# A square root on ScalarE taken as the exponential of half a logarithm, with one table set for the pass

## The chip, the cores and the metric

The kernel runs on one core of one Trainium2 chip. The metric is device time in microseconds (us) of one execution, as the median of several runs; lower is better. Engines are named as the profile names them: PE (TensorE matmuls; PEld its weight loads), DVE (VectorE), ACT (ScalarE), POOL (GpSimd) and SP (SyncE, which starts DMAs). Each engine works through its own list of instructions in order and waits for the others through semaphores.

## The reference, cut to what matters

Four graph layers, each followed by a layer norm, over 3125 nodes of 64 features and 103125 edges sorted by target. The change lies in the first layer, an attention in hyperbolic space. Per edge it needs a distance:

```python
def log_map_zero(x, c=C):
    norm = jnp.maximum(jnp.linalg.norm(x, axis=-1, keepdims=True), MIN_NORM)
    t = jnp.clip(np.sqrt(c) * norm, MIN_NORM, 1.0 - 1e-05)
    return jnp.arctanh(t) * x / t
...
diff = mobius_add(h_hyper[src], -h_hyper[dst])
diff_t = log_map_zero(diff)
av = attn_vec[etype]
score = leaky_relu(jnp.einsum('ed,ehd->eh', diff_t, av))
m = jax.ops.segment_max(score, dst, num_segments=N)
ex = jnp.exp(score - m[dst])
```

So three functions of ScalarE's tables occur for each edge: a root (for t), a logarithm (arctanh(t) is half of log(1 + t) minus log(1 - t)), and an exponential (the softmax).

## The kernel before, in words

`prepare` and `tables` lay out the edges and build a table of messages in DRAM (up to about 255 us). `attention`, called the pass here, handles the edges. `graph_layers` does the other three layers at the end.

The pass has 864 columns of 128 edges. A step `t` takes four columns: 216 steps. A block `b` is eight steps, so 32 columns: 27 blocks. The name `ph` is the step's place in its block of eight, 0 to 7. The order of work on each engine is written out by hand, one loop over `t` per engine:

- POOL gathers the source rows of a step by four indirect DMAs (L863) into a ring of 16 steps.
- PE turns the one-hot matrices of the targets (L877), multiplies them by node data (L886), adds up weighted messages by target (`sums`, L896), and counts edges between nodes (L913, L916).
- ACT copies the turned one-hots (`ohT`, L1003) and a widened one-hot (`oh32`, L1008) for PE, a small column (L969), and empties the count bank (`empty_bank`, L961), which PE needs before it counts again.
- DVE makes one-hots (L1038, L1060, L1062), products and their sums (L1048, L1051), weighs the messages by the exponentials (L1083) and adds PE's sums to the result (L1072).

Once a block there is a chain for the distances and the softmax. At `ph` 0 DVE computes the squared distance `w["m"]` for the 32 columns (L1103 to L1126) and signals `square_ready`. ACT takes its root into `w["t"]` (L972), signals `root_ready`, empties the count bank once, and waits for `t_ready`. DVE, after it has weighed one step, added sums and made the one-hots of counts, clips `w["t"]` (L1134) and signals `t_ready`. Then ACT takes the two logarithms of 1 + t and 1 - t (L981, L982), after which it goes on to `ohT` and `oh32` of that step. DVE forms the score (L1148 to L1160). At `ph` 1 to 3 the running maximum of the scores is found in scans on DVE, with small transposes on PE. At `ph` 4 ACT takes two exponentials (L992 on a 1x4 tile and L996 on 128x128); DVE first needs them at `ph` 5.

ScalarE evaluates a function from a table set that has to be loaded. In the compiled program an ACT_TABLE_LOAD stands ahead of the Sqrt of L972, one ahead of the Ln of L981 and one ahead of the Exp of L992: three a block, 81 in the pass. Copies and casts need none.

The weighing of messages runs 13 steps behind the distances (`LAG`), so after the last products the pass drains for some 45 us with less and less in flight.

Of the kernel before, what the change touches and what calls it, by code (L numbers as in the profile page):

```python
# [10 lines left out]
ALU = mybir.AluOpType  # L11
ACT = mybir.ActivationFunctionType
# [736 lines left out]
def rounds_of(t):  # L749

    return range(t * PER // BS, (t + 1) * PER // BS) if 0 <= t < STEPS else range(0)


def attention(nc, g):
# [5 lines left out]
    with Scope(nc, "att") as s:  # L760
# [6 lines left out]
        w = {n: s.sb(f"w_{n}", [P, BLOCK]) for n in ("u", "a", "m", "den", "inv", "b", "t", "poly", "rt", "lg", "l1", "l2")}  # L767
# [19 lines left out]
        cinT, scale = aux[:, P:P + 2], aux[:, P + 8:P + 8 + H]  # L787
# [5 lines left out]
            s.sem(n) for n in ("primed", "static_loaded", "oh_ready", "turned_ready", "ohT_ready", "oh32_ready", "xd_ready",  # L793
                               "qd_ready", "products", "val_ready", "part_ready", "part_taken", "hot_ready",
                               "counted", "evacuated", "flushed", "block_loaded", "block_done"))
        (math, square_ready, root_ready, t_ready, logs_ready, score_ready, scoreT_ready, ends_ready, endsT_ready, sources_ready,
         chain_ready, cinT_ready, cin_ready, low_ready, back_ready, ex_ready, rise_ready, factor_ready, minus_ready, scale_ready,
         scaled) = (
            s.sem(n) for n in ("math", "square_ready", "root_ready", "t_ready", "logs_ready", "score_ready", "scoreT_ready",
                               "ends_ready", "endsT_ready", "sources_ready", "chain_ready", "cinT_ready", "cin_ready",  # L800
                               "low_ready", "back_ready", "ex_ready", "rise_ready", "factor_ready", "minus_ready",
                               "scale_ready", "scaled"))
# [4 lines left out]
        def phase(t):  # L807

            b = t // BS - 1
            return (b, t % BS) if 0 <= b < BLOCKS else (None, None)  # L810
# [6 lines left out]
        def tab_values(engine, b, a, n, top):  # L817
            return nc.values_load_multi_w_load_instructions(
                tab[0:1, b % 2, a:a + n], engines=[engine], min_val=0, max_val=top,
                skip_runtime_bounds_check_because="from one item to the next the window goes up by at most one")[1]  # L820
# [134 lines left out]
        @block.scalar  # L955
        def _(act):
            def empty_bank(r, at):
                act.wait_ge(counted, r + 1)
                if r % FLUSH == 0 and r >= 2 * FLUSH:
                    act.wait_ge(flushed, 16 * (r // FLUSH - 1))  # L960
                act.copy(windows[:, bass.ds(at, BANKW)], cnt[r % 2][:, 0:BANKW]).then_inc(evacuated, 1)  # L961

            act.wait_ge(primed, 1)
            for t in range(-2, LAST):
                u, p, rounds = t + 2, t - LAG, rounds_of(t - 1)
                b, ph = phase(t)
                if 0 <= t < STEPS:
                    act.wait_ge(xd_ready, t + 1)
                    act.copy(qd[:, t // BS % 2, t % BS * S:(t % BS + 1) * S], xd[t % 2][:, :, SQ]).then_inc(qd_ready, 1)  # L969
                if ph == 0:  # L970
                    act.wait_ge(square_ready, b + 1)
                    act.activation(w["t"][:], w["m"][:], ACT.Sqrt).then_inc(root_ready, 1)  # L972
                if rounds:
                    r = rounds[0]
                    if r % PER == 0:
                        act.wait_ge(block_loaded, LOADS * (r // PER + 1))
                    at = tab_values(mybir.EngineType.Activation, r // PER, EVAC + r % PER, len(rounds), 2 * BUF - BANKW)
                    empty_bank(r, at[0])
                if ph == 0:
                    act.wait_ge(t_ready, b + 1)  # L980
                    act.activation(w["l1"][:], w["t"][:], ACT.Ln, bias=g.one[:])  # L981
                    act.activation(w["l2"][:], w["t"][:], ACT.Ln, bias=g.one[:], scale=-1.0).then_inc(logs_ready, 1)  # L982
                if ph == 2:
                    act.wait_ge(endsT_ready, b + 1)
                    act.copy(fsrc[:, :, 1:BLOCK], fends[:, :, 0:BLOCK - 1]).then_inc(sources_ready, 1)
                    act.copy(bsrc[:, :, 0:BLOCK - 1], bends[:, :, 1:BLOCK]).then_inc(sources_ready, 1)
                if ph == 3:
                    act.wait_ge(cinT_ready, b + 1)
                    act.copy(cin[:], cinT).then_inc(cin_ready, 1)
                if ph == 4:  # L990
                    act.wait_ge(rise_ready, b + 1)
                    act.activation(factor[:], rise[:], ACT.Exp, scale=-1.0 / 9).then_inc(factor_ready, 1)  # L992
                    act.wait_ge(back_ready, b + 1)
                    if b >= 2:
                        act.wait_ge(val_ready, BS * (b - 1))
                    act.activation(ex[:, b % 2], back.rearrange("p (h c) -> p h c", h=H), ACT.Exp, scale=1.0 / 9).then_inc(ex_ready, 1)  # L996
                    act.wait_ge(factor_ready, b + 1)
                    act.activation(factor[:], factor[:], ACT.Copy, bias=-1.0).then_inc(minus_ready, 1)
                if u < STEPS:
                    act.wait_ge(turned_ready, u + 1)  # L1000
                    if u >= 2:
                        act.wait_ge(xd_ready, u - 1)
                    act.copy(ohT[:, u % 2], turned[:, 0:S, :]).then_inc(ohT_ready, 1)  # L1003
                if 0 <= p < STEPS:
                    act.wait_ge(oh_ready, p // 2 + 1)
                    if p >= 2:
                        act.wait_ge(part_ready, 2 * (p - 1))
                    act.copy(oh32[:, p % 2], oh[:, p % OHS].rearrange("p n j -> p j n")).then_inc(oh32_ready, 1)  # L1008
                for r in rounds[1:2]:
                    empty_bank(r, at[1])  # L1010

        @block.vector
        def _(dve):
# [9 lines left out]
            n = [0]  # L1023

            def m(ins):

                n[0] += 1
                ins.then_inc(math, 1)
                return n[0]
# [65 lines left out]
            def distances(b):  # L1095

                half = slice(b % 2 * BS, (b % 2 + 1) * BS)
                G, Q = gram[:], qd[:, b % 2]
                p = ring[:, half].rearrange("p s j c -> p (s j) c")[:, :, SQ]
                psrc = ring[:, half].rearrange("p s j c -> p (s j) c")[:, :, PS:CF].rearrange("p c h -> p h c")  # L1100
                dve.wait_ge(products, 2 * BS * (b + 1))
                dve.wait_ge(qd_ready, BS * (b + 1))
                gr = m(dve.tensor_reduce(G, red[:, :, 0:GROUPS - H], X, ALU.add))  # L1103
                u = m(dve.tensor_tensor(w["u"][:], p, Q, ALU.mult))
                s0 = m(dve.tensor_tensor(w["m"][:], p, Q, ALU.add))
                after(u)
                den = m(dve.scalar_tensor_tensor(w["den"][:], G, 1.0, w["u"][:], ALU.add, ALU.add))
                a = m(dve.scalar_tensor_tensor(w["a"][:], G, 1.0, Q, ALU.add, ALU.add))
                after(den)
                low_den = m(dve.tensor_scalar(w["inv"][:], w["den"][:], 1e-10, None, ALU.max))  # L1110
                s1 = m(dve.tensor_tensor(w["m"][:], w["m"][:], G, ALU.add))
                after(low_den)
                inv = m(dve.reciprocal(w["inv"][:], w["inv"][:]))
                after(s1)
                s2 = m(dve.tensor_tensor(w["m"][:], w["m"][:], w["den"][:], ALU.mult))
                after(inv)
                a2 = m(dve.tensor_tensor(w["a"][:], w["a"][:], w["inv"][:], ALU.mult))
                after(s2)
                s3 = m(dve.tensor_tensor(w["m"][:], w["m"][:], w["inv"][:], ALU.mult))
                b2 = m(dve.scalar_tensor_tensor(w["b"][:], p, 1.0, w["inv"][:], ALU.subtract, ALU.mult))  # L1120
                after(s3)
                s4 = m(dve.tensor_tensor(w["m"][:], w["m"][:], w["inv"][:], ALU.mult))
                after(a2)
                m(dve.tensor_tensor(z[:], psrc, w["a"][:].unsqueeze(1).to_broadcast([P, H, BLOCK]), ALU.mult))
                after(s4)
                dve.tensor_scalar(w["m"][:], w["m"][:], 1e-20, 1.0, ALU.max, ALU.min).then_inc(square_ready, 1)  # L1126
                after(b2)
                return m(dve.tensor_tensor(z2[:], red[:, :, GROUPS - H:GROUPS].rearrange("p c h -> p h c"),
                                           w["b"][:].unsqueeze(1).to_broadcast([P, H, BLOCK]), ALU.mult))
# [66 lines left out]
            for t in range(-3, LAST):  # L1196
                b, ph = phase(t)
# [563 lines left out]
```

## Time and profile before

| | |
|---|---|
| median of 3 runs | 1801.71 us (1795.4 to 1806.41) |
| the profiled execution, its own time | 1809.14 us |
| its span | 1807.2 us |
| busy in the span: DVE | 1486.8 us (82%) |
| PE | 1328.3 us (73%) |
| POOL | 1027.6 us (57%) |
| ACT | 858.2 us (47%) |
| mean granted TensorE clock | 0.896 of full |

The profile is of one execution. The span runs from the first instruction to the last. The share of an engine that was busy says little by itself; what counts is which engine had no idle time in a stretch, and, where it had, who ended its wait. The granted clock is what the chip allowed TensorE, 1.00 being full speed.

### The profile page before, as it was taken

How to read it: one execution, taken by the hardware profiler on the slowest of the kernel's cores; microseconds unless marked ns; L12 is line 12 of the kernel's file. 1: busy time of each engine (PE TensorE's matmuls, PEld its weight loads, DVE VectorE, ACT ScalarE, POOL GpSimd, SP SyncE). 2: the span in 40 equal slices, each digit the busy share in tenths (PEclk: the TensorE clock that was granted, in tenths of full speed). 3: DMA queues.
4: the chain of work that ended last, by engine and by line, in shares of the span. 5: the costliest groups of instructions: out<-in, count | busy, mean ns of one | idle time of the engine just before them, and what ended most of it. 6: DMA issues, size and time to landing. Idle time of an engine off the chain costs nothing. (4 is left out here: it accounts for less than half of the span.)

```text
span 1807.2 us, 33910 instructions
## 1 busy us (share of the span) xinstructions
PE 1328.3 (73%) x9910; PEld 1076.4 (60%) x9917; DVE 1486.8 (82%) x3361; ACT 858.2 (47%) x1704; POOL 1027.6 (57%) x1124
## 2 busy tenths in 40 slices
PE   2354526787887787887877777777777777688987
PEld 1122215666666666666666666666666664278977
DVE  6467755799999999999899999999999978845555
ACT  3765643454445545544455554445555443213540
POOL 1164347777777777777777777777777730000000
PEclk9687865699989999999899999999999978989989
DMA  4265566655566566565656566666666642900000
GB/s 106 13 238 209 240 264 172 176 172 172 173 176 173 176 174 177 172 175 169 175 165 176 173 177 174 176 177 173 181 180 175 176 97 96 371 1 2 2 2 19
DMA packets 95725, 279.91 MB, mean 155 GB/s; under 512 B 33626, under 2 KB 37695, under 8 KB 90870
## 3 DMA queue, kind: packets, MB, share of 16 engines
q0 software_dynamic: 56640, 165.84, 34.3%
q1 hardware_dynamic: 34786, 110.86, 16.2%
q10 hardware_dynamic: 4128, 1.05, 0.4%
q8 instruction: 93, 1.52, 0.3%
q14 instruction: 78, 0.64, 0.1%
HBM read 192.96 MB, written 84.71 MB: 154 GB/s over the span
## 5 line engine op out<-in xcount | busy, mean ns | idle before, releaser
L863 POOL DMA_INDIRECT att_ring<-message_table,l_msg_col x864 | 931.8, 1078 | 277.5 <-issue 260.3
L896 PE MATMUL att_part<-att_val,att_oh 128*128 128x265 f32 x1728 | 500.4, 438 | 184.6 <-ACT att_oh L1008 145.6
L896 PEld LDWEIGHTS att_part<-att_val,att_oh 128*128 128x128 f32 x1728 | 345.8, 210 | 278.8 <-ACT att_oh L1008 197.9
L961 ACT CAST att_windows<-att_cnt 128x500 f32 x405 | 232.5, 574 | 581.7 <-PE att_cnt L916 571.0
L886 PE MATMUL att_xd<-l_node,att_ohT 128*128 x1728 | 249.0, 289 | 32.3 <-issue 26.5
L1083 DVE TENSOR_TENSOR att_val<-att_ring,att_ex 128x1056 f32<-128x1056 f32 x216 | 269.7, 1249 | 0.9
L886 PEld LDWEIGHTS att_xd<-l_node,att_ohT 128*128 128x128 f32 x1728 | 221.7, 201 | 40.3 <-issue 40.1
L916 PE MATMUL att_cnt<-att_cell_h,att_lane_h 128*128 128x100 bf16 x1620 | 221.3, 268 | 0.0
L1072 DVE TENSOR_TENSOR g_sums<-g_sums,att_part 128x265 f32 x432 | 183.2, 424 | 39.9 <-PE att_part L896 26.8
L916 PEld LDWEIGHTS att_cnt<-att_cell_h,att_lane_h 128*128 128x128 bf16 x1620 | 145.5, 116 | 34.6 <-issue 9.4
L1008 ACT CAST att_oh<-att_oh 128x512 f32<-128x512 bf16 x216 | 142.8, 662 | 11.1 <-PE att_part L896 11.1
L1048 DVE TENSOR_TENSOR att_prod<-att_xd,att_ring 128x384 f32<-128x384 f32 x216 | 118.5, 549 | 31.9 <-DMA att_ring<-message_table,l_msg_col 28.3
L1060 DVE TENSOR_TENSOR att_lane_h<-g_count,l_from_col 128x512 bf16<-128x512 bf16 (+1 forms) x216 | 140.7, 651 | 0.0
L599 PE MATMUL tab_pm<-l0t_wp,l0t_xT 128*128 128x512 bf16 x293 | 89.6, 462 | 69.2 <-PEq L107 26.0
L1003 ACT CAST att_ohT<-att_turned 128x512 f32<-128x512 bf16 x216 | 125.7, 582 | 23.4 <-PE att_turned L877 23.4
L1051 DVE TENSOR_REDUCE att_red<-att_prod 128x48 f32<-128x384 f32 x216 | 119.5, 553 | 7.4
L1062 DVE TENSOR_TENSOR att_cell_h<-g_count,l_cell_col 128x400 bf16<-128x400 bf16 (+1 forms) x216 | 116.7, 541 | 0.0
L877 PE MATMUL att_turned<-g_ident_b,att_oh 128*128 128x128 bf16 x864 | 89.9, 229 | 28.0 <-DVE att_oh L1038 27.2
L599 PEld LDWEIGHTS tab_pm<-l0t_wp,l0t_xT 128*128 128x128 bf16 x300 | 33.0, 115 | 120.2 <-issue 94.4
L913 PE MATMUL att_cnt<-att_windows,g_ident_h 128*128 x405 | 86.9, 215 | 17.2 <-ACT att_windows L961 16.9
L1366 PE MATMUL tail_acc<-g_sums,tail_matrix 128*128 128x128 f16 x1250 | 91.7, 237 | 8.9 <-DVE g_sums L1594 8.7
L1366 PEld LDWEIGHTS tail_acc<-g_sums,tail_matrix 128*128 128x128 f16 x1250 | 88.9, 158 | 11.4 <-DVE g_sums L1594 6.5
(354 smaller groups left out, 1808.2 us busy)
## 6 DMA issues: line engine op xcount, KB each, us to landing
matrix<-att_windows SPq DMA_DIRECT2D x81, 525.0 KB
message_table<-tab_row SPq DMA_DIRECT2D x25, 1476.0 KB, 6.1
tail_matrix<-matrix SPq DMA_DIRECT2D x8, 1950.0 KB, 17.2
att_ring<-message_table,l_msg_col POOLq DMA_INDIRECT x864, 3.5
tail_matrix<-matrix SPq DMA_DIRECT2D x2, 1975.0 KB, 27.6
att_brk<-breaks SPq DMA_DIRECT2D x27, 64.5 KB
rows<-prep_f SPq DMA_DIRECT2D x2, 816.0 KB
prep_w<-in_L_gnn_rel_weight ACTq DMA_DIRECT2D x2, 512.0 KB, 6.9
```

Of the source, the lines that this page charges most:

```text
L599: mm = pe.matmul(pm[hf % 3][:, q * 8:(q + 1) * 8, :].rearrange("p a d -> p (a d)"), g.xT[:, i, part, :], g.wp[:, k, cols], start=(k == 0), ...
L863: pool.indirect_dma_start(out=ring[:, t % RING, j, :], out_offset=None, in_=g.msg_dram[:, :], in_offset=bass.IndirectOffsetOnAxis(ap=g.msg ...
L886: m = pe.matmul(xd[u % 2][:, j, 0:NODE], ohT[:, u % 2, j, :], g.node[:, bass.ds(at[j // 2], 1), :].rearrange("p a d -> p (a d)"), start=Tr ...
L896: m = pe.matmul(part[j][:, 0:OUTC], oh32[:, p % 2, 2 * j + h, :], val[:, p % 2, 2 * j + h, :], start=(h == 0), stop=(h == 1))
L916: m = pe.matmul(cnt[r % 2][:, bass.ds(at[j], CELLS)], lane_h[:, slot[0], slot[1], :, j], cell_h[:, slot[0], slot[1], :, j], start=False, s ...
L961: act.copy(windows[:, bass.ds(at, BANKW)], cnt[r % 2][:, 0:BANKW]).then_inc(evacuated, 1)
L1003: act.copy(ohT[:, u % 2], turned[:, 0:S, :]).then_inc(ohT_ready, 1)
L1008: act.copy(oh32[:, p % 2], oh[:, p % OHS].rearrange("p n j -> p j n")).then_inc(oh32_ready, 1)
L1060: dve.tensor_tensor(lane_h[:, t % 2, 0:n], g.count4[:].unsqueeze(1).to_broadcast([P, n, P, STEP]), of_items(g.from_col).to_broadcast([P, n ...
L1072: dve.tensor_tensor(to, to, part[j][:, 0:OUTC], ALU.add).then_inc(part_taken, 1)
L1083: dve.tensor_tensor(val[:, p % 2, :, 0:MSG].rearrange("p j (h c) -> p j h c", h=H), ring[:, p % RING, :, MSG0:ROW].rearrange("p j (h c) -> ...
L1366: mm = pe.matmul(acc[q.no % 2][:, k].rearrange("p b d -> p (b d)"), matrix[:, j * P:(j + 1) * P, i], parts[q.layer % 2][:, i].rearrange("p ...
```

## The change

ACT loads the table set `natural_log_exp_and_others`, which holds both Ln and Exp, once ahead of the pass. At `ph` 0 the root is no longer an ACT Sqrt: ACT takes Ln of the squared distance into `w["l1"]`, signals a new semaphore `log_ready`, waits for it itself, and takes Exp of half of that into `w["t"]`. The lower clip of the squared distance goes from 1e-20 to 1e-19.

```diff
+            act.preload_act_table_set("natural_log_exp_and_others")
             act.wait_ge(primed, 1)
             for t in range(-2, LAST):
...
                 if ph == 0:
                     act.wait_ge(square_ready, b + 1)
-                    act.activation(w["t"][:], w["m"][:], ACT.Sqrt).then_inc(root_ready, 1)
+                    act.activation(w["l1"][:], w["m"][:], ACT.Ln).then_inc(log_ready, 1)
+                    act.wait_ge(log_ready, b + 1)
+                    act.activation(w["t"][:], w["l1"][:], ACT.Exp, scale=0.5).then_inc(root_ready, 1)
...
-                dve.tensor_scalar(w["m"][:], w["m"][:], 1e-20, 1.0, ALU.max, ALU.min).then_inc(square_ready, 1)
+                dve.tensor_scalar(w["m"][:], w["m"][:], 1e-19, 1.0, ALU.max, ALU.min).then_inc(square_ready, 1)
```

The order of instructions on ACT at `ph` 0 of the first block, before (`att_w_m` is the squared distance, `att_w_t` its root, `att_w_l` a logarithm, `att_windows` the counts):

```order
L969 COPY att_qd<-att_xd 128x4
L972 ACT_TABLE_LOAD
L972 ACTIVATE att_w_t<-att_w_m 128x32
L818 TENSOR_LOAD att_tab
L961 ISA
L961 COPY att_windows<-att_cnt 128x500
L981 ACT_TABLE_LOAD
L981 ACTIVATE att_w_l<-att_w_t,g_one 128x32
L982 ACTIVATE att_w_l<-att_w_t,g_one 128x32
```

The same place after the change (line numbers are up by one to three):

```order
L970 COPY att_qd<-att_xd 128x4
L973 ACTIVATE att_w_l<-att_w_m 128x32
L975 ACTIVATE att_w_t<-att_w_l 128x32
L818 TENSOR_LOAD att_tab
L961 ISA
L961 COPY att_windows<-att_cnt 128x500
L984 ACTIVATE att_w_l<-att_w_t,g_one 128x32
L985 ACTIVATE att_w_l<-att_w_t,g_one 128x32
```

Both table loads are gone there and one activation is added; the third load, at `ph` 4, is gone too. Over the whole program the compiled list of ACT holds 115 table loads before and 35 after: 81 in the pass become one, ahead of its first instruction, and the 34 outside the pass stay. The lists of DVE, PE, POOL and SP hold the same instructions in the same order.

## Rows read from the trace of the kernel before

**Rows 1.** The page's busy times: engine, us, share of span, instructions.
```profile
PE 1328.3 (73%) x9910; PEld 1076.4 (60%) x9917; DVE 1486.8 (82%) x3361; ACT 858.2 (47%) x1704; POOL 1027.6 (57%) x1124
```

**Rows 2.** Windows, stretch 370 to 1480 us: length, then busy by engine, clock, DMA.
```profile
370.00:1480.00 1110.00, 880.72 (x6021) 739.15 (x6021) 1048.19 (x2502) 554.25 (x1252) 849.54 (x785) 0.94 0.60 172
```

**Rows 3.** Groups of ACT: operation, count, busy us, mean ns, idle before.
```profile
L972 ACT ACT_TABLE_LOAD x27 | 34.6, 1283 | 0.5
...
L992 ACT ACT_TABLE_LOAD x27 | 34.6, 1283 | 0.5
...
L981 ACT ACTIVATE att_w_l<-att_w_t,g_one 128x32 f32<-128x32 f32 x27 | 8.7, 321 | 0.7 <-DVE att_w_t L1134 0.3
...
L972 ACT ACTIVATE att_w_t<-att_w_m 128x32 f32<-128x32 f32 x27 | 6.2, 229 | 20.1 <-DVE att_w_m L1126 20.0
```

**Rows 4.** Waits of DVE, 370 to 1480 us: total us, times, longest.
```profile
DVE g_sums L1072 <- PE att_part L896: 21.2, 40, 3.3
DVE g_sums L1072 <- issue: 9.8, 16, 1.2
DVE att_oh L1038 <- ACT att_oh L1008: 6.8, 11, 1.2
```

**Rows 5.** Timeline, `ph` 0 of one block: start, duration, instruction, idle before.
```profile
900.88 1.28 ACT L972 ACT_TABLE_LOAD   x1
...
902.65 0.23 ACT L972 ACTIVATE att_w_t<-att_w_m 128x32 f32<-128x32 f32 x1 [0.50 <-DVE att_w_m L1126]
...
903.79 0.58 ACT L961 CAST att_windows<-att_cnt 128x500 f32 x1 [0.91 <-PE att_cnt L916]
...
904.39 1.28 ACT L981 ACT_TABLE_LOAD   x1
...
905.28 0.29 DVE L1134 TENSOR_SCALAR att_w_t<-att_w_t 128x32 f32<-128x32 f32 x1
...
905.68 0.32 ACT L981 ACTIVATE att_w_l<-att_w_t,g_one 128x32 f32<-128x32 f32 x1
```

**Rows 6.** Timeline, `ph` 4 of that block and the start of `ph` 5.
```profile
925.53 0.58 ACT L961 CAST att_windows<-att_cnt 128x500 f32 x1 [2.45 <-PE att_cnt L916]
...
926.12 1.28 ACT L992 ACT_TABLE_LOAD   x1
...
927.42 0.20 ACT L992 ACTIVATE att_factor<-att_rise 1x4 f32<-1x4 f32 x1
...
928.95 2.06 PE L896 MATMUL att_part<-att_val,att_oh 128*128 128x265 f32 x8 [0.86 <-ACT att_oh L1008]
```

**Rows 7.** Timeline, DVE's one-hots at the start of `ph` 5 of another block.
```profile
702.23 0.69 DVE L1038 TENSOR_TENSOR att_oh<-g_count,l_lane_col 128x1024 bf16<-128x1024 bf16 x1 [1.25 <-ACT att_oh L1008]
```

**Rows 8.** Timeline, PE's next work at the start of `ph` 6 of one block.
```profile
660.46 0.49 PE L928 MATMUL att_aux<-att_factor,att_oh 1*128 1x4 f32 x2 [1.12 <-issue]
```

**Rows 9.** Timeline, the drain after the last products.
```profile
1484.94 0.17 DVE L1134 TENSOR_SCALAR att_w_t<-att_w_t 128x32 f32<-128x32 f32 x1
...
1486.88 0.32 ACT L981 ACTIVATE att_w_l<-att_w_t,g_one 128x32 f32<-128x32 f32 x1
...
1487.44 0.19 DVE L1148 TENSOR_TENSOR att_w_lg<-att_w_l 128x32 f32<-128x32 f32 x1 [1.63 <-ACT att_w_l L982]
...
1501.45 0.28 ACT L996 ACTIVATE att_ex<-att_aux 128x128 f32<-128x128 f32 x1 [0.74 <-PE att_aux L947]
```

**Rows 10.** Timeline, the first ACT instruction of the pass.
```profile
268.99 0.59 ACT L1003 CAST att_ohT<-att_turned 128x512 f32<-128x512 bf16 x1 [18.02 <-PE att_turned L877]
```

**Rows 11.** Windows, one block each; columns as in Rows 2.
```profile
900.30:944.00 43.70, 34.34 (x245) 28.72 (x245) 42.47 (x102) 22.82 (x52) 31.83 (x30) 1.00 0.57 167
944.00:988.00 44.00, 34.81 (x245) 29.64 (x245) 42.52 (x103) 22.53 (x52) 34.25 (x33) 0.96 0.61 176
...
1209.50:1255.20 45.70, 36.52 (x245) 30.66 (x245) 42.70 (x102) 22.44 (x52) 35.64 (x34) 0.93 0.61 175
```

**Rows 12.** Timeline, PE's sums at the start of `ph` 1.
```profile
951.00 3.55 PE L896 MATMUL att_part<-att_val,att_oh 128*128 128x265 f32 x8 [2.03 <-ACT att_oh L1008]
```

More of the change, by code:

```diff
@@ L795, in attention @@
                                "counted", "evacuated", "flushed", "block_loaded", "block_done"))
-        (math, square_ready, root_ready, t_ready, logs_ready, score_ready, scoreT_ready, ends_ready, endsT_ready, sources_ready,
+        (math, square_ready, log_ready, root_ready, t_ready, logs_ready, score_ready, scoreT_ready, ends_ready, endsT_ready, sources_ready,
          chain_ready, cinT_ready, cin_ready, low_ready, back_ready, ex_ready, rise_ready, factor_ready, minus_ready, scale_ready,
          scaled) = (
-            s.sem(n) for n in ("math", "square_ready", "root_ready", "t_ready", "logs_ready", "score_ready", "scoreT_ready",
+            s.sem(n) for n in ("math", "square_ready", "log_ready", "root_ready", "t_ready", "logs_ready", "score_ready", "scoreT_ready",
                                "ends_ready", "endsT_ready", "sources_ready", "chain_ready", "cinT_ready", "cin_ready",
```

## The prediction

> **What bounds the kernel now.** I read the busy times of the page first. DVE leads with 1486.8 us of the 1807.2 us span, ACT has 858.2 us [rows 1]. That is an average over three stages, so I took the windows next, for the steady part of the pass. In the 1110 us from 370 to 1480 DVE is busy 1048.19 us, PE 880.72, POOL 849.54, and ACT only 554.25 [rows 2]. DVE is at 94%: the pass can't get shorter there by more than DVE's idle time, 1110 - 1048.19 = 61.8 us, unless DVE's own work shrinks, and this change leaves DVE's instructions as they are. The reader is to see from the start that ACT, the engine the change relieves, is idle half of the time.
>
> The groups of ACT give what is removed: three kinds of table load (the one at L981 has the same figures as the two shown), 27 each, 1283 ns each, 34.6 us a kind [rows 3], so 103.8 us in all. What that is worth depends on what ACT, and after it DVE, waits for at those three places. DVE's waits are the third view: 21.2 us for PE's sums, 9.8 us for nothing that the profile shows, and 6.8 us in 11 waits for ACT's `oh32` copy [rows 4]. Only the last kind names ACT. The timeline of single blocks is the fourth view, and it decides.
>
> **The Sqrt's load (`ph` 0): nothing.** The load starts at 900.88, well ahead of its data, and is over at 902.16. ACT then still idles 0.50 us for DVE's squared distance [rows 5]. All 27 Sqrt activations together have 20.1 us of idle time ahead of them, ended by DVE [rows 3]. The load is covered by that wait; taking it away lengthens the wait.
>
> **The added Exp and wait: nothing on the path.** One Sqrt of 229 ns becomes an Ln and an Exp. The nearest row for Ln on this shape is 321 ns, for Exp the 229 ns of the Sqrt [rows 3]. Between the two ACT waits for its own semaphore. No row shows that handover; I bound it by 0 and by 0.2 us (the length of one such small instruction) and take 0.1. The root comes 0.32 + 0.1 + 0.23 - 0.23 = 0.42 us later: 903.3 instead of 902.88. DVE touches it at 905.28 [rows 5], 2 us later. Behind the root in ACT's list is the emptying of a count bank, which waits 0.91 us for PE until 903.79 [rows 5], so 0.5 us of cover is left for what PE needs. Without that cover it would cost at most 0.42 x 27 = 11 us.
>
> **The Ln's load (`ph` 0): nearly nothing.** ACT finishes the bank at 904.37 and loads until 905.67. But the Ln also needs DVE's clipped root, which is done at 905.28 + 0.29 = 905.57; the Ln starts at 905.68 [rows 5]. So 1.28 us of load buy 0.1 us here (0.03 to 0.25 in most blocks; one block around 855 us has 0.8). What follows, `ohT`, `oh32` and then PE's sums, comes that much earlier, but in this stretch DVE is busy with the series and the scores and waits for neither. I take 0. The bounds are 0 and 27 x 0.15 = 4 us.
>
> **The Exp's load (`ph` 4): 3.5 us.** Here ACT has all its data: the bank is done at 926.11, the load follows at 926.12, the Exp at 927.42 [rows 6]. The full 1.28 us is on ACT's path in all 27 blocks, 34.6 us, and `ohT`, `oh32` and PE's next sums wait behind it: PE idles 0.86 us [rows 6]. But DVE adds those sums much later. DVE notices only where its one-hot at `ph` 5 waits for `oh32`: in five blocks, the longest by 1.25 us [rows 7], the others by 0.98, 0.59, 0.42 and 0.22. That makes 3.5 of the 6.8 us [rows 4]; the other waits on `oh32` are at `ph` 7, far from a load. Each of the five is shorter than 1.28, so each can go whole. The knock-on through PE is unknown: sums that begin up to 0.86 us earlier could shorten DVE's later waits for PE, 21.2 us in all [rows 4], of which about 14 us lie in `ph` 5 to 7. PE, however, begins its sums of `ph` 6 and 7 about 1.1 us after its previous work in nearly every block, with no releaser in the profile [rows 8], so something other than ACT holds it there. Bounds 0 and 14, I take 0, nearest to the fact that the gap in `ph` 6 and 7 has nothing to do with ACT.
>
> **The drain: 1.3 us.** After the last products nothing covers. The clipped root is done at 1485.11, the Ln starts at 1486.88, and DVE then waits 1.63 us for it [rows 9]; 1.28 of that is the load. The exponential's load there is covered: ACT idles 0.74 us for PE before L996 [rows 9]. Here a page speaks: the Trainium skill, "ScalarE: Activation LUTs", section "What ACT_TABLE_LOAD costs", puts a switch of sets at 1283 ns plus a drain of 1380 ns, about 2.66 us. This trace agrees with the first figure and not with the second: bank end 926.11 to Exp 927.42 is 1.31 us [rows 6]. By the page's price the drain term would be 2.7 us instead of 1.3, and nothing else would change, since the waits at `ph` 5 are shorter than either.
>
> **The new load ahead of the pass: nothing.** ACT idles 18.02 us before its first instruction there [rows 10], which covers 1.28 us.
>
> **Sum.** 3.5 + 1.3 = 4.8, so about 5 us off. Against the profiled execution, 1809.1 - 5 = 1804; that execution lies 7.4 us above the median of the runs, 1801.7. Against the median: 1797.
>
> **The rivals.**
>
> *TensorE keeps its full clock more often (faster).* DVE is busy 42.5 to 42.8 us in every block, yet blocks take 43.7 us where the granted clock is 1.00, 44.0 at 0.96 and 45.7 at 0.93 [rows 11]. The clock thus decides most of the spread. In about 20 of the 24 steady blocks the eight sums of `ph` 1 run near the 1.2 GHz level, 3.55 us against 2.03 to 2.06 at 2.4 GHz, after 2.03 us in which PE waited for ACT [rows 12]. The change shortens that wait by 0.1 to 0.2 us and PE's wait at `ph` 5 by up to 0.86. The Trainium skill ("TensorE: Matmul & The Clock Gate", Part 1) says that the clock follows how busy PE has been; the trace has the slow stretches behind PE's longest idle times, which fits. If the slow stretches of `ph` 1 went, it is 20 x 0.4 = 8 us more, 1789. If all 24 blocks (1081 us) took 43.7, it is 33 us, 1764. Against it: the 2 us wait at `ph` 1 is set by DVE's clipped root and stays above 1.8 us. Chance 0.17, of which 0.13 below 1784.
>
> *The clock falls more often (slower).* Same mechanism, other sign. Six of the 24 steady blocks have slow sums in `ph` 6 and take 1.6 us or more above the common 44.1. With the load gone PE does the sums of `ph` 5 earlier and then idles longer ahead of `ph` 6, where it waits anyway. If half of the other 18 blocks got the slow stretch, it is 9 x 1.6 = 14 us more, near 1811; all of them, 29 us more, 1826. It decides the sign from four such blocks on (6 us). Chance 0.08, of which 0.04 above 1820.
>
> *The root comes too late (slower).* If the handover between Ln and Exp were 2 us and not 0.1, DVE would wait at the clip: beyond 2.0 us of slack every 0.1 us costs 2.7 us; the bank would be late from 0.5 us on. At 1 us of handover PE's counts start 0.8 us late at `ph` 0, at most 22 us, 1819. No such gap between small ACT instructions is in the timeline. Chance 0.02.
>
> *Nothing changes.* A load might be put back ahead of some function; but one load is left in the pass's list. Then 1802. Taken with small effects that eat the 5 us: 0.08.
>
> **The numbers.** Forecast as worked out, give or take 6 us: 0.65. The rest is above. A change of 1% (18 us) is what I call telling from none. Faster than 1784: 0.14. Slower than 1820: 0.04. Within: 0.82. The range from 1782 to 1806 leaves out about 0.1 on each side: below, the strong form of the clock rival; above, the slower ones. It takes in the bounds of the Ln's load and of PE's knock-on, 4 + 14 us.
>
> **What would show it.** In the profile after: one table load in the pass and 104 us less of them; ACT's busy time 858 - 104 + 9 + about 1 (one load) = 764. The idle time ahead of ACT's first Ln of a block, where the Sqrt stood, grows to some 45 us. DVE's busy time stays within 2 us of 1486.8. Its waits for `oh32` fall from 6.8 to about 3.3 us. PE's gap ahead of `ph` 5 shrinks from 0.7 or 0.86 us to about 0.5, and L1148 in the drain waits about 0.3 us. The granted clock in the steady part is near 0.94; if it is 0.97 or more, the first rival has happened, and at 0.91 or less the second. Wrong would be: DVE's waits for PE well below 21 us at an unchanged clock (then the knock-on through PE was worth more than 0), or a wait at L1134.

## The result

| | before | changed |
|---|---|---|
| median, 20 runs each | 1800.18 us (1794.4 to 1813.16) | 1810.92 us (1801.2 to 1818.47) |
| ratio, 95% interval | | 1.0056 [1.0038, 1.0074] |
| the profiled execution | 1809.14 us, span 1807.2 | 1804.05 us, span 1802.3 |

The kernel became 0.56% slower where 0.3% faster was forecast. The two profiled executions say the opposite: that of the changed kernel is 5.1 us the shorter, and at 1804.05 us it lies where the prediction put it. That is luck: the first happened to be a long execution of its kernel and the second a short one. A second set of the changed kernel, with 12 runs against 23, gave 1.0033 [1.0004, 1.0062].

### The profile page after: what moved, and what is told of

Its sections match the earlier page's. It is cut to its first block and busy times, and to the rows that moved or that the text cites. A ratio compares the mean times of both kernels' runs of the same rounds, so it can differ in the third digit from the quotient of the medians.

```text
span 1802.3 us, 33857 instructions
## 1 busy us (share of the span) xinstructions
PE 1327.0 (74%) x9910; PEld 1074.7 (60%) x9917; DVE 1485.0 (82%) x3361; ACT 762.4 (42%) x1651; POOL 1033.8 (57%) x1124
## 3 DMA queue, kind: packets, MB, share of 16 engines
q0 software_dynamic: 56640, 165.84, 34.6%
## 5 line engine op out<-in xcount | busy, mean ns | idle before, releaser
L896 PE MATMUL att_part<-att_val,att_oh 128*128 128x265 f32 x1728 | 493.4, 433 | 169.9 <-ACT att_oh L1011 106.9
L896 PEld LDWEIGHTS att_part<-att_val,att_oh 128*128 128x128 f32 x1728 | 342.0, 208 | 261.7 <-ACT att_oh L1011 156.7
L886 PE MATMUL att_xd<-l_node,att_ohT 128*128 x1728 | 248.8, 289 | 43.0 <-ACT att_ohT L1006 24.9
L1051 DVE TENSOR_TENSOR att_prod<-att_xd,att_ring 128x384 f32<-128x384 f32 x216 | 118.5, 549 | 36.5 <-DMA att_ring<-message_table,l_msg_col 32.8
L877 PE MATMUL att_turned<-g_ident_b,att_oh 128*128 128x128 bf16 x864 | 90.7, 230 | 28.0 <-DVE att_oh L1041 27.2
```

The costliest lines, as they stand in the source:

```text
L886: m = pe.matmul(xd[u % 2][:, j, 0:NODE], ohT[:, u % 2, j, :], g.node[:, bass.ds(at[j // 2], 1), :].rearrange("p a d -> p (a d)"), start=Tr ...
L896: m = pe.matmul(part[j][:, 0:OUTC], oh32[:, p % 2, 2 * j + h, :], val[:, p % 2, 2 * j + h, :], start=(h == 0), stop=(h == 1))
```

## The profile after

The page's busy times, to be set beside [rows 1]:

```profile
PE 1327.0 (74%) x9910; PEld 1074.7 (60%) x9917; DVE 1485.0 (82%) x3361; ACT 762.4 (42%) x1651; POOL 1033.8 (57%) x1124
```

The window of the steady part, as in [rows 2], and DVE's waits in it, as in [rows 4]:

```profile
370.00:1480.00 1110.00, 882.60 (x6033) 740.30 (x6031) 1049.45 (x2514) 467.30 (x1204) 855.15 (x785) 0.94 0.61 172
```
```profile
DVE g_sums L1075 <- PE att_part L896: 19.9, 37, 3.2
DVE g_sums L1075 <- issue: 7.1, 11, 1.1
DVE att_prod L1051 <- DMA att_ring<-message_table,l_msg_col: 5.9, 6, 2.5
DVE att_oh L1041 <- ACT att_oh L1011: 4.1, 8, 0.8
```

ACT lost 95.8 us of work and DVE's busy time moved by 1.8 us. DVE's wait for `oh32` fell from 6.8 to 4.1 us, but a second profile of the same changed kernel (e1 below) has 6.2:

```profile
DVE att_oh L1041 <- ACT att_oh L1011: 6.2, 10, 0.8
```

The five waits at `ph` 5 that the prediction counted are gone in both profiles. Others have come at `ph` 3, 0.2 to 0.8 us each, 1.6 us together in the first profile and 2.6 in the second. The groups of ACT, as in [rows 3]:

```profile
L984 ACT ACTIVATE att_w_l<-att_w_t,g_one 128x32 f32<-128x32 f32 x27 | 8.7, 321 | 27.4 <-DVE att_w_t L1137 27.4
...
L975 ACT ACTIVATE att_w_t<-att_w_l 128x32 f32<-128x32 f32 x27 | 6.2, 230 | 0.9
L973 ACT ACTIVATE att_w_l<-att_w_m 128x32 f32<-128x32 f32 x27 | 6.2, 229 | 56.3 <-DVE att_w_m L1129 56.3
...
L963 ACT ACT_TABLE_LOAD x1 | 1.3, 1283 | 12.2 <-PEq L107 12.2
```

The loads are gone and idle time stands in their place: 56.3 us ahead of the Ln where the Sqrt had 20.1, and 27.4 us ahead of the logarithms where there had been 0.7. The timeline of `ph` 0, as in [rows 5], and PE's sums after it, as in [rows 12]:

```profile
890.23 0.23 ACT L973 ACTIVATE att_w_l<-att_w_m 128x32 f32<-128x32 f32 x1 [1.74 <-DVE att_w_m L1129]
...
890.50 0.23 ACT L975 ACTIVATE att_w_t<-att_w_l 128x32 f32<-128x32 f32 x1
...
891.42 0.57 ACT L961 CAST att_windows<-att_cnt 128x500 f32 x1 [0.70 <-PE att_cnt L916]
...
892.86 0.18 DVE L1137 TENSOR_SCALAR att_w_t<-att_w_t 128x32 f32<-128x32 f32 x1
...
893.07 0.32 ACT L984 ACTIVATE att_w_l<-att_w_t,g_one 128x32 f32<-128x32 f32 x1 [1.07 <-DVE att_w_t L1137]
...
894.68 2.73 PE L896 MATMUL att_part<-att_val,att_oh 128*128 128x265 f32 x7 [1.78 <-ACT att_oh L1011]
```

The handover from Ln to Exp costs 0.04 us (890.46 to 890.50). The root is there at 890.73, 2.1 us before DVE touches it. The Ln starts 0.03 us after the clipped root, and PE's wait is 1.78 us here, 1.86 in the median of the 23 steady blocks (the third block to the 25th), where it was 2.04. In the drain DVE waits 0.19 us for the logarithms instead of 1.63 [rows 9]:

```profile
1481.17 0.20 DVE L1151 TENSOR_TENSOR att_w_lg<-att_w_l 128x32 f32<-128x32 f32 x1 [0.19 <-ACT att_w_l L985]
```

So each local effect on ACT came as worked out. What differs between blocks is TensorE's clock. Three blocks of the changed kernel, columns as in [rows 11]:

```profile
1252.21:1295.38 43.17, 33.75 (x245) 28.62 (x245) 42.34 (x102) 19.13 (x50) 33.72 (x32) 1.00 0.60 175
1159.13:1207.63 48.50, 39.53 (x244) 32.20 (x244) 42.95 (x102) 18.64 (x49) 38.14 (x35) 0.86 0.59 168
1339.49:1383.58 44.09, 34.92 (x245) 29.67 (x245) 42.44 (x102) 19.06 (x50) 34.34 (x33) 0.96 0.62 177
```

The same work takes 43.2 us or 48.5 us. PE's sums in the block of 48.5 us, the longest of the 23, one row a step from `ph` 0 to 7:

```profile
1160.19 2.03 PE L896 MATMUL att_part<-att_val,att_oh 128*128 128x265 f32 x8 [1.13 <-issue]
1165.97 2.06 PE L896 MATMUL att_part<-att_val,att_oh 128*128 128x265 f32 x8 [1.71 <-ACT att_oh L1011]
1171.37 3.32 PE L896 MATMUL att_part<-att_val,att_oh 128*128 128x265 f32 x8 [0.38 <-DVE g_sums L1075]
1177.80 2.03 PE L896 MATMUL att_part<-att_val,att_oh 128*128 128x265 f32 x8 [0.73 <-ACT att_oh L1011]
1182.92 2.03 PE L896 MATMUL att_part<-att_val,att_oh 128*128 128x265 f32 x8 [0.47 <-issue]
1188.59 3.47 PE L896 MATMUL att_part<-att_val,att_oh 128*128 128x265 f32 x8 [0.59 <-issue]
...
1195.44 3.55 PE L896 MATMUL att_part<-att_val,att_oh 128*128 128x265 f32 x8
1202.38 3.59 PE L896 MATMUL att_part<-att_val,att_oh 128*128 128x265 f32 x8 [1.12 <-ACT att_oh L1011]
```

The reader is to see that the sums of `ph` 1 ran at full clock there (2.06 us after a wait of 1.71), and those of `ph` 2, 5, 6 and 7 near half clock. In the kernel before 17 of the 23 blocks had half-clock sums at `ph` 1, as in [rows 12]; here 12 have.

**What such a stretch costs depends on its place.** I took the 23 steady blocks of nine profiles of kernels without fills (before, changed, and e1, e3, e5 to e8, e11 below), 207 blocks, and sorted them by which sums took over 2.9 us (3.1 at `ph` 6). In 35 of them DVE also waited for a gather, which lengthens a block whatever the clock does. The table has the other 172, with the mean time from one block's first distance instruction to the next:

| half-clock sums in the block | blocks | mean us |
|---|---|---|
| none | 21 | 43.39 |
| `ph` 1 alone | 70 | 44.17 |
| `ph` 4 alone | 9 | 44.34 |
| `ph` 2 alone | 8 | 44.65 |
| `ph` 5 alone | 5 | 45.37 |
| `ph` 1 and 6 | 32 | 45.84 |
| `ph` 5 and 6 | 4 | 46.97 |
| other | 23 | |

At `ph` 1 a stretch goes with 0.8 us more, at `ph` 4 with 1.0, at `ph` 2 with 1.3, at `ph` 5 with 2.0, and at `ph` 6 with 1.7 on top of `ph` 1. I put the low price at `ph` 1 down to the series and the scores, which keep DVE busy there; no run tests that. A least-squares fit to all 207 blocks, with one price for each place and one for each microsecond that DVE waited for a gather, says about the same: 0.65, 1.16, 0.86, 1.61, 1.67 and 1.01 us at `ph` 1, 2, 4, 5, 6 and 7, and 0.3 us a block left over.

## The experiments

Ratios are to the kernel before, with 95% intervals. "Wait" is PE's median idle time ahead of its sums of `ph` 1 in the one profile of each kernel; the two counts are of half-clock sums in its 23 steady blocks; "clock" is the mean granted clock over the timed runs of the kernel. Each ratio is to runs of the kernel before on the same chip, but the groups ran on different chips: e1 to e4 on one, e5 to e8 and e12 to e15 on another, e9 to e11 on a third. Of the first set of the changed kernel the chip is not on record, and its second set, e1, is from the first of these.

| kernel | ratio | wait, us | at `ph` 1 | elsewhere | clock |
|---|---|---|---|---|---|
| before | 1 | 2.04 | 17 | 11 | 0.8986 |
| changed | 1.0056 [1.0038, 1.0074] | 1.86 | 12 | 17 | 0.8953 |
| e1 changed, again | 1.0033 [1.0004, 1.0062] | 1.86 | 12 | 15 | 0.8941 |
| e2 late load, Sqrt | 1.0170 [1.0132, 1.0208] | 3.18 | 16 | 25 | 0.8783 |
| e3 load at `ph` 4 | 1.0022 [1.0001, 1.0043] | 1.87 | 16 | 16 | 0.8947 |
| e4 `ph` 0 loads, one late | 1.0191 [1.0152, 1.0230] | 3.19 | 16 | 23 | 0.8768 |
| e5 Exp load gone | 0.9990 [0.9967, 1.0013] | 2.06 | 19 | 5 | 0.8988 |
| e6 both `ph` 0 loads | 0.9993 [0.9973, 1.0013] | 2.04 | 18 | 8 | 0.8974 |
| e7 longer root | 0.9983 [0.9962, 1.0004] | 2.04 | 20 | 5 | 0.9000 |
| e8 Ln load | 1.0000 [0.9977, 1.0024] | 2.04 | 10 | 18 | 0.8969 |
| e9 changed, `ph` 1 filled | 1.0035 [1.0013, 1.0058] | 0.05 | 0 | 23 | 0.9055 |
| e10 before, `ph` 1 filled | 1.0068 [1.0038, 1.0097] | 0.21 | 0 | 21 | 0.9073 |
| e11 small delay | 1.0011 [0.9991, 1.0030] | 1.98 | 16 | 11 | 0.8976 |
| e12 e11, 5 to 7 filled | 1.0010 [0.9986, 1.0034] | 1.98 | 17 | 5 | 0.9003 |
| e13 before, 5 to 7 filled | 0.9959 [0.9933, 0.9986] | 2.04 | 19 | 7 | 0.9028 |
| e14 changed, 5 to 7 filled | 0.9991 [0.9964, 1.0017] | 1.82 | 12 | 13 | 0.9016 |
| e15 changed, 0 and 5 to 7 filled | 1.0009 [0.9987, 1.0032] | 0.06 | 0 | 17 | 0.9189 |

### First group: which of the loads

**e1**, no edit.

> The changed kernel unaltered, so that its clock and waits can be read on the chip of the next three. Theory A (the load that stood at ph 4 kept ACT and PE in a rhythm that TensorE's clock liked better): 1.005 of the kernel before, and a mean granted clock lower than that of before by 0.002 to 0.01. Theory B (the longer way to the root at ph 0 delays what follows it): the same ratio, but an equal clock. Theory C (the measured slowdown belongs to the chip and the day): ratio 1.000.

Theory C falls by its interval, barely; the clock is lower by 0.0045 than that of before over all its runs, and by 0.0051 than in those of the same chip.

**e2**, in the kernel before:

```diff
                     act.wait_ge(t_ready, b + 1)
+                    act.preload_act_table_set("natural_log_exp_and_others")
                     act.activation(w["l1"][:], w["t"][:], ACT.Ln, bias=g.one[:])
```

> The kernel before with its Sqrt and the two loads of ph 0; the set loaded ahead of the logarithms holds Exp too, so the load at ph 4 is gone and nothing else. Theory A: slower than before, 1.004 to 1.006, as the whole change. Theory B: not slower, 0.997 to 1.000, since only the recorded waits of 3.5 us at ph 5 can go.

**e3**, in the changed kernel:

```diff
                     act.wait_ge(rise_ready, b + 1)
+                    act.preload_act_table_set("natural_log_exp_and_others")
                     act.activation(factor[:], rise[:], ACT.Exp, scale=-1.0 / 9).then_inc(factor_ready, 1)
```

> The changed kernel with a load of the same set put back ahead of the exponentials at ph 4. Theory A: back to 1.000 of before. Theory B: stays at 1.005 or a little more.

**e4**, in the changed kernel:

```diff
+                    act.preload_act_table_set("natural_log_exp_and_others")
                     act.wait_ge(square_ready, b + 1)
...
                     act.wait_ge(t_ready, b + 1)
+                    act.preload_act_table_set("natural_log_exp_and_others")
```

> The changed kernel with loads of the same set put back at both places of ph 0, ahead of the root's Ln and ahead of the two logarithms; ph 4 stays without. Theory A: stays at 1.005. Theory B: at least 1.005, since the way to the root is as long as in the change. If the absence of the loads at ph 0 is itself what costs (PE's stretch at ph 1), it goes back to 1.000.

No theory had 1.017 and 1.019. My edit was not what its text says: the load stood behind ACT's wait for `t_ready`, where before the change it ran during that wait. So e2 and e4 test another thing, 1.28 us on ACT's path at `ph` 0, and PE's wait ahead of `ph` 1 grew to 3.2 us. A block of e2 with its window, then PE's sums of `ph` 1, 5 and 6:

```profile
954.68:1002.97 48.29, 38.99 (x245) 32.36 (x245) 43.21 (x102) 21.40 (x51) 37.92 (x35) 0.86 0.60 169
```
```profile
962.75 3.90 PE L896 MATMUL att_part<-att_val,att_oh 128*128 128x265 f32 x8 [3.12 <-ACT att_oh L1009]
...
984.88 3.67 PE L896 MATMUL att_part<-att_val,att_oh 128*128 128x265 f32 x8 [0.62 <-issue]
991.94 3.71 PE L896 MATMUL att_part<-att_val,att_oh 128*128 128x265 f32 x8
```

25 half-clock sums beyond `ph` 1, against 11, and DVE's waits for PE's sums went to 36.5 us from 21.2:

```profile
DVE g_sums L1073 <- PE att_part L896: 36.5, 71, 1.5
DVE g_sums L1094 <- PE att_aux L928: 12.6, 15, 1.1
```

A delay of 1.14 us a block, 31 us over 27 blocks, cost 31 to 34 us. By the prices of the fit the half-clock sums of e2's profile are worth 51 us where those of before are worth 27. e3, at 1.0022 [1.0001, 1.0043], lies between the 1.000 of theory A and the 1.005 of theory B and settles neither.

### Second group: the loads where they stood

In e5, e6 and e8 the load stands ahead of ACT's wait. **e5**, in the kernel before; **e8**, the same edit in the changed kernel:

```diff
+                    act.preload_act_table_set("natural_log_exp_and_others")
                     act.wait_ge(t_ready, b + 1)
```

**e6**, in the changed kernel, has this and the same line ahead of `act.wait_ge(square_ready, b + 1)`. **e7**, in the kernel before:

```diff
-                    act.activation(w["t"][:], w["m"][:], ACT.Sqrt).then_inc(root_ready, 1)
+                    act.activation(w["l1"][:], w["m"][:], ACT.Sqrt).then_inc(log_ready, 1)
+                    act.wait_ge(log_ready, b + 1)
+                    act.activation(w["t"][:], w["l1"][:], ACT.Copy).then_inc(root_ready, 1)
```

> The kernel before, with its Sqrt; the set with Ln and Exp is loaded ahead of ACT's wait for t_ready, where the Ln's load stood, so the two loads of ph 0 stand where they stood and only the one at ph 4 is gone. Theory P (what costs is at ph 0: PE's wait ahead of ph 1 falls from 2.03 to 1.86 us, TensorE's half-clock stretch comes later, where DVE has no cover): equal to or a little faster than before, 0.997 to 1.000, clock 0.899. Theory A (the missing load at ph 4 costs): slower, 1.003 to 1.006, clock 0.895.

> The changed kernel with loads put back at both places of ph 0 where they stood before the change, ahead of ACT's waits; ph 4 without. Theory P: back to 0.998 to 1.000, clock 0.899, PE's wait ahead of ph 1 2.03 us again. Theory A, and theory B (the longer way to the root delays what follows): 1.003 to 1.006.

> The kernel before with all its loads; the Sqrt writes a scratch tile, ACT waits for itself and copies it to the root's tile, so the root is as late as in the change. Theory B: 1.003 to 1.006. Theories P and A: 1.000, since 2 us of slack stand ahead of DVE's use.

> The changed kernel with one load put back, ahead of ACT's wait for t_ready at ph 0, where the Ln's load stood. Theory P: as e6, 0.998 to 1.000 and clock 0.899, since the Sqrt's load was wholly covered. Theories A and B: 1.003 to 1.006.

All four lie at 0.998 to 1.000. The missing load at `ph` 4 costs nothing that can be seen (e5), nor does the longer way to the root (e7). With the one load back ahead of the logarithms there is no slowdown (e8), though it adds 34.6 us of work to ACT. The clock came back in part: 0.8974 in e6 and 0.8969 in e8, where theory P had 0.899 and the changed kernel has 0.8953 and 0.8941. e6 and e8 ran on another chip than e1, and a slowdown that arises on some chips only would look the same; e13 and e14 below bear on that. Two steady rows of e7, `ph` 1 and `ph` 6 of one block (44.23 us):

```profile
939.36 3.74 PE L896 MATMUL att_part<-att_val,att_oh 128*128 128x265 f32 x8 [2.05 <-ACT att_oh L1010]
...
967.19 2.06 PE L896 MATMUL att_part<-att_val,att_oh 128*128 128x265 f32 x8
```

### Third group: time against load, and the wait filled

**e11**, in the changed kernel (`pad` is a tile of its own):

```diff
                     act.wait_ge(t_ready, b + 1)
+                    act.activation(pad[:], w["t"][:], ACT.Copy)
```

> The changed kernel with one small copy of 128x32 on ACT ahead of the two logarithms, no table load: it delays oh32 by 0.1 to 0.2 us, so that PE waits about 2.0 us again. Theory P: back to 0.998 to 1.001 and clock 0.897 to 0.899, since the length of the wait counts and not what fills it. If it is the table load itself that helps, 1.003 to 1.006.

1.0011, a hair above what theory P had: a small copy does about what the load did, so what helps is that ACT is later and not that a table is loaded. Its interval [0.9991, 1.0030] lies below that of the first set of the changed kernel and overlaps that of e1.

**e9** in the changed kernel, **e10** in the kernel before, on PE:

```diff
                 b, ph = phase(t)
+                if ph == 1:
+                    for _ in range(8):
+                        pe.matmul(aux[:, 0:P], g.ident[:], g.ident[:], start=True, stop=True)
```

> The changed kernel with eight matmuls that nobody reads (128x128, f32, into the part of the aux bank that is free then) at PE's start of ph 1, in the 1.9 us in which PE waits for oh32. Theory P, in its form that TensorE's clock carries the whole loss: the half-clock stretches of ph 1 and 2 go, clock 0.92 or more, 0.985 to 0.995 of the kernel before. If the clock is not what costs (a wait on ACT or DVE moved), it stays at 1.003 to 1.006 or gets worse by the eight matmuls.

> The kernel before with the same eight matmuls in its 2.03 us wait. Theory P: as e9 within 0.002, that is, without the clock's falls at ph 1 and 2 the change itself is worth 0 to -0.002. Otherwise the changed kernel stays 0.003 to 0.006 above this one.

Wrong. In e9 the sums of `ph` 1 run at full clock always and the mean clock is the higher by 0.007 than before, but the time is what was written down for the case that the clock is not the cost. e10 is 0.0033 above e9, outside both of its forecasts. So theory P in that form, with the mean clock as the whole loss, fell here. What the traces show is that the half-clock sums have moved. PE in e9: `ph` 7 of one block first, `ph` 0 of the next, then the fill and the sums of `ph` 1:

```profile
929.41 3.71 PE L896 MATMUL att_part<-att_val,att_oh 128*128 128x265 f32 x8 [1.34 <-issue]
...
936.31 2.03 PE L896 MATMUL att_part<-att_val,att_oh 128*128 128x265 f32 x8 [1.13 <-issue]
...
940.17 2.01 PE L925 MATMUL att_aux<-g_ident 128*128 128x128 f32 x16
942.01 1.96 PE L896 MATMUL att_part<-att_val,att_oh 128*128 128x265 f32 x8
```

And e10, the kernel before without its half-clock sums at `ph` 1, is 0.68% slower than with them (7 runs): 21 stand in other steps instead of 11, 10 of them at `ph` 6 instead of 5. The fill itself holds nothing up in the usual block: in both kernels the sums of `ph` 1 start 0.05 us after ACT's `oh32`, as without it. From here on theory P means that the place of the stretches counts.

### Fourth group: the steps filled where it hurts

**e13** in the kernel before, **e14** in the changed one, **e12** in e11, at the end of PE's step; **e15** is e14 with eight such matmuls at the end of `ph` 0 too:

```diff
+                if ph in (5, 6, 7):
+                    if ph == 5:
+                        pe.wait_ge(minus_ready, b + 1)
+                    if ph == 6:
+                        pe.wait_ge(scaled, b + 1)
+                    for _ in range(4):
+                        pe.matmul(aux[:, 0:P], g.ident[:], g.ident[:], start=True, stop=True)
```

> e11 (the change with the small delay) with four unread matmuls at PE's end of ph 5, 6 and 7. Theory P with place (a half-clock stretch at ph 1 is covered by DVE's work, one at ph 5 to 7 is not): the stretches stay at ph 1 and leave ph 5 to 7, blocks of 43.7 to 44.1 us, 0.985 to 0.993 of before. If the stretches are not the price: 1.000 to 1.003.

> The kernel before with the same fills at ph 5, 6 and 7. Theory P with place: 0.985 to 0.993. Otherwise 1.000 or slower by what the extra matmuls cost.

> The changed kernel with the same fills. Theory P with place: within 0.002 of e13, as the stretches that the change had moved can no longer fall at ph 5 to 7; a few may stay at ph 2. Otherwise 0.003 to 0.006 above e13.

> The changed kernel with those fills and the eight matmuls at the end of ph 0. Theory P with place: if all gaps are filled the clock stays up almost always (0.93 or more over the whole span) and the time is 0.983 to 0.990; if the stretches only move on to ph 2 to 4, it is 0.995 to 1.003.

In all four profiles no sums of `ph` 6 and 7 are at half clock any more. e13 is faster than the kernel before, the only version that is, by 0.41% [0.14, 0.67]; the changed kernel gains about as much from the same fill (1.0056 or 1.0033 to 0.9991).

Measured against what was written down, theory P with place did badly all the same. e13's gain is a third of what I expected. e12, at 1.0010, is where it was to be if the stretches were not the price. e14 lies 0.0032 above e13 and not within 0.002. e15 came out as forecast for stretches that only move on: 17 are left, 12 of them at `ph` 2, and 0.9189, the highest clock of all, goes with 1.0009.

The traces explain part of this. In e14 13 stretches are left at `ph` 2 and 5, in e13 7 at `ph` 2 to 5. By the prices of the fit, which used neither profile, e14's are worth 25.6 us and e13's 22.0; the runs put the two 3.3 us apart in their means (2.5 in their medians, 5.8 by the two ratios). The same pair bears on the chips: both ran on the second one, and the changed kernel was the slower there too, between two kernels with the same fills. In e12 another wait has grown. DVE's longest total in the steady part is for the gathers, 18.6 us, where e11 has 8.3 and the kernel before 2.0:

```profile
DVE att_prod L1060 <- DMA att_ring<-message_table,l_msg_col: 18.6, 20, 3.8
DVE g_sums L1084 <- PE att_part L897: 9.5, 24, 0.7
```

DVE's waits for PE's sums are the shortest of all the profiles, and the gathers take the gain back. e5 has the same, 20.4 us for gathers. What made the gathers late in these profiles and not in those of e7 or e13, on the same chip, no run shows.

## Why the prediction was wrong, step by step

- **The Sqrt's load, nothing; the added Exp, nothing; the new load, nothing.** Right. The handover was 0.04 us where 0.1 was taken; e7 had no cost.
- **The Exp's load, 3.5 us; the drain, 1.3 us.** The drain went as said, 1.63 to 0.19 us. The five waits at `ph` 5 went too, but as others came, the total for `oh32` fell to 4.1 us in one profile and 6.2 in the other, not to 3.3. e5, which has the first alone, is at 0.9990 [0.9967, 1.0013]; 3.5 us would be 0.998. Not refuted, too small to see.
- **The knock-on through PE, "I take 0".** DVE's waits for PE's sums were 19.9 and 18.4 us in the two profiles of the changed kernel, against 21.2. The row was misread: not about 14 but 20.5 of those 21.2 us lie at `ph` 6 and 7. That widens the bound and leaves the sum as it is.
- **The Ln's load, "I take 0", bounds 0 and 4 us of gain.** This is the step that failed. I looked for who waits for the 0.15 us and found nobody, which was right, and concluded that shortening PE's wait is worth between nothing and a gain. With it the kernel was 6 to 11 us slower. e8 and e11 differ from the changed kernel in this place alone, and are at 1.0000 and 1.0011.
- **The rival of the falling clock.** Its price was about right, its place wrong. I gave it 0.08 and put it at `ph` 5 and 6, by way of the missing load at `ph` 4 (e5 speaks against that). The other clock rival had the right place, `ph` 1, and the wrong sign: fewer half-clock sums at `ph` 1 were to be a gain of 0.4 us each, but e9 and e10 show that others come elsewhere, at 1.3 to 2.5 times the price. It also took 20 of 24 blocks to have them, where 17 of 23 did.
- **The signs.** The idle time ahead of the first Ln was to be some 45 us; the recorded rows give 20.1 + 34.6 = 54.7, and 56.3 was measured. The clock of the steady part was to tell the rivals, and it is 0.94 in both profiles. One profile was too coarse for this.

How well does the clock account for the size? The three sets with PE's wait at 1.9 us (changed, e1, e3; 44 runs) average 1810.5 us at a clock of 0.8948; the five with it at 2.0 (e5 to e8, e11; 60 runs) 1804.8 at 0.8981; the kernel before (116 runs) 1804.7 at 0.8986. Within those 116 runs a clock higher by 0.001 goes with 1.4 us less, within the 44 and within the 60 with 0.8 us less. So 0.0038 stands for 3 to 5 of the 5.8 us. That is a correlation. It also says that the stretches were not only moved: with two levels, 1.00 and 0.50, a mean lower by 0.0038 over 1805 us is an estimated 14 us more at half clock in a run. More of them and dearer places are both in the loss.

The prices of the fit can be set against it. The half-clock sums of the 23 steady blocks are worth 31.8, 28.5 and 34.3 us in the profiles of changed, e1 and e3, and 20.7, 24.9, 21.4, 28.2 and 27.2 in those of e5 to e8 and e11: 31.5 on average against 24.5. The kernel before has 27.0. Among the filled kernels the prices fit e9 (31.4), e13 (22.0) and e14 (25.6). They do not fit e10 (30.7, only 3.7 above before where the runs have 12) or e15 (22.0, 5 below before where the runs have nothing).

What is shown, then, is where the loss arises, within the limit that e8 and e11 ran on other chips than e1. That TensorE's clock carries it is argued from these correlations. What stays open is why a wait of 2.04 us goes with more half-clock sums at `ph` 1 than one of 1.86. e8's one profile has the 2.04 us and yet 10 at `ph` 1 and 18 elsewhere, at a ratio of 1.0000 over 12 runs; 8 of the 18 are at `ph` 4, where they cost little more than at `ph` 1. No experiment moved a stretch and changed nothing else.

## What to carry to other kernels

A wait that nobody's result depends on can still go with where TensorE's clock falls (e9 and e10 filled it and the falls stood elsewhere), and a fall in one step can be cheaper than one a few steps later. So price a change of an engine's idle time with both signs, even at 0.15 us a block. When several waits of an engine are near each other, as those of DVE for PE and for the gathers, look at all of them after each change. Where single blocks of the same work differ by 12% with the granted clock, compare clocks and times over many runs: here the pair of profiles alone showed the forecast's 5 us, while the kernel had become slower.

## What the runs showed of the hardware

- A table load on ACT took 1283 ns, and the next activation began 0.02 us behind it [rows 6]. Put behind a semaphore wait it lengthened PE's wait by 1.14 us (2.04 to 3.18 in e2); ahead of that wait it cost nothing that could be measured (e8).
- Matmuls that nobody reads, 2.0 us of them in a wait of 2 us, made the sums after them run at full clock every time (e9, e10, e15: 0 half-clock sums of 23 blocks at `ph` 1), and more half-clock sums stood in other steps: at `ph` 2 9 times in e9 where the changed kernel has 4, at `ph` 6 10 times in e10 where the kernel before has 5.
- The mean granted clock doesn't order kernels: 0.9073 went with 1.0068 and 0.8986 with 1.
